# The rows of maxima go to the query stacks from GpSimd's queue instead of ACT's

**Profiler page.** One profiled execution on the slowest core, in us unless ns is written; L12 is line 12 of the kernel. 1 busy time (PEld: TensorE's weight loads), 2 busy tenths in 40 slices (PEclk: granted clock), 3 DMA queues, 4 the chain that ended last, 5 costly groups with the idle time before them and its releaser, 6 DMA issues.

```text
span 1028.5 us, 12134 instructions
## 1 busy us (share of the span) xinstructions
PE 924.0 (90%) x3889; PEld 522.5 (51%) x3889; DVE 649.3 (63%) x1281; ACT 415.8 (40%) x789; POOL 116.7 (11%) x101
## 2 busy tenths in 40 slices
PE   5875889999999879999899888999999997999958
PEld 2534444544666535544656645554655754455425
DVE  4756678883742778885561768887472468788221
ACT  2110236765220326767221134767322034677420
POOL 7022100000220300000220300000022110000000
PEclk9988889999999999999999998999999999999979
DMA  8100287712100177740220058760220037770020
GB/s 273 45 0 1 46 113 88 84 45 83 64 19 1 34 103 97 86 77 4 83 82 1 0 99 105 84 107 3 83 82 1 0 62 111 88 85 11 2 82 21
DMA packets 42827, 63.03 MB, mean 61 GB/s; under 512 B 9704, under 2 KB 28936, under 8 KB 42760
## 3 DMA queue, kind: packets, MB, share of 16 engines
q1 hardware_dynamic: 40992, 61.64, 34.2%
q10 hardware_dynamic: 1416, 0.53, 0.2%
q0 software_dynamic: 352, 0.01, 0.0%
HBM read 25.99 MB, written 2.10 MB: 27 GB/s over the span
## 4 chain that ended last, share of the span: by engine, by line
PE 52%; issue 27%; DVE 7%; DMA 5%; POOL 4%; SPq 3%; ACT 2%; POOLq 0%; DVEq 0%; ACTq 0%
PE PS L1054 22%; PE PS L1207 9%; PE PS L1247 8%; PE PS L1223 8%; DMA QS<-max_rows 3%; SPq L425 2%; POOL rstd L506 2%; PE PS L1320 2%; DVE nat L784 1%; DMA WO<-in_L_xattn_wo 1%; DMA KS<-k_parts 1%; PE PS L1301 1%; DVE neg_max L935 1%; ACT PROB L693 1%; DVE stats L763 1%
## 5 line engine op out<-in xcount | busy, mean ns | idle before, releaser
L935 DVE TENSOR_REDUCE neg_max<-PS 128x1 f32<-128x512 f32 x512 | 323.8, 681 | 65.6 <-PE PS L1207 62.2
L693 ACT ACTIVATE PROB<-PS 128x512 f32<-128x512 f32 x512 | 270.8, 601 | 124.3 <-PE PS L1223 123.2
L1207 PE MATMUL PS<-KS,QS 96*128 96x512 f32 x384 | 177.6, 479 | 21.1 <-DMA QS<-max_rows 9.4
L1223 PE MATMUL PS<-QS,KS 98*128 98x512 f32 x384 | 156.2, 413 | 0.8 <-ACT PROB L693 0.8
L1247 PE MATMUL PS<-PROB,V 128*17 128x512 f32 x1024 | 133.9, 598 | 6.5 <-DMA QS<-max_rows 6.5
L1207 PEld LDWEIGHTS PS<-KS,QS 96*128 96x128 f32 x384 | 75.0, 198 | 112.4 <-DVE neg_max L935 69.1
L506 POOL TENSOR_TENSOR rstd<-var_eps,minus_half 128x2 f32<-128x2 f32 (+1 forms) x40 | 33.5, 839 | 718.8 <-DVE var_eps L773 718.8
L1223 PEld LDWEIGHTS PS<-QS,KS 98*128 98x128 f32 x384 | 74.9, 197 | 20.5 <-ACT PROB L693 8.8
L588 ACT ACTIVATE geluT<-PS 128x512 f32<-128x512 f32 x32 | 19.1, 597 | 128.0 <-PE PS L1054 128.0
L1054 PE MATMUL PS<-actT,W 128*128 128x512 f32 x128 | 58.6, 618 | 1.1 <-ACT actT L625 1.1
L1054 PE MATMUL PS<-W,hT 128*128 128x256 f32 x256 | 56.2, 380 | 3.7 <-DVE hT L885 3.7
(11 more groups left out here) (155 smaller groups left out, 1178.7 us busy)
## 6 DMA issues: line engine op xcount, KB each, us to landing
W<-in_L_xattn_w SPq DMA_DIRECT2D x8, 1024.0 KB, 7.5
QS<-q_parts SPq DMA_DIRECT2D x64, 128.0 KB, 4.7
KS<-k_parts SPq DMA_DIRECT2D x64, 128.0 KB, 4.9
QS<-q_parts SPq DMA_DIRECT2D x64, 64.0 KB, 2.3
KS<-k_parts SPq DMA_DIRECT2D x64, 64.0 KB, 2.3
QS_lent<-q_parts SPq DMA_DIRECT2D x32, 128.0 KB, 4.6
KS_lent<-k_parts SPq DMA_DIRECT2D x32, 128.0 KB, 4.9
x_in<-in_x SPq DMA_DIRECT2D x4, 512.0 KB, 3.6
```

The lines of the kernel that those rows point to most:

```text
L693: act.activation(PROB[:, blk % 2, s % NJ, half, :], PS[:, SCORE_BANK + u % SCORE_BANKS, :], ACT.Exp, scale=KD ** -0.5).then_inc(exped.sem, 1)
L935: nc.vector.tensor_reduce(neg_max[:, g % 2, c:c + 1], PS[:, n % MAX_BANKS, :], AX.X, ALU.max, negate=True).then_inc(max_red.sem, 1)
L1207: pe.matmul(PS[:, n % MAX_BANKS, :], QS[slot][0:ROW_MAX, j, t * P:(t + 1) * P], KS[slot][0:ROW_MAX, j, :], start=True, stop=True).then_inc ...
L1223: pe.matmul(PS[:, SCORE_BANK + u % SCORE_BANKS, :], KS[slot][0:ROWS, j, st * P:(st + 1) * P], QS[slot][0:ROWS, j, :], start=True, stop=Tru ...
```

**Starting point.**

| | before |
|---|---|
| median of 3 runs | 1033.01 us (1031.96 to 1035.9) |
| profiled execution | 1030.19 us, span 1028.5 us |
| PE busy | 924.0 us (90%) |
| DVE busy | 649.3 us (63%) |
| ACT busy | 415.8 us (40%) |
| GpSimd (POOL) busy | 116.7 us (11%) |
| issues of `max_rows`, ACT | 32, of 16 KB |

**Task.**

```python
q = jnp.einsum('btd,mdhk->mbhtk', n1, mha_wq) + mha_bq[:, None, :, None, :]
kk = jnp.einsum('btd,mdhk->mbhtk', n1, mha_wk) + mha_bk[:, None, :, None, :]
v = jnp.einsum('btd,mdhk->mbhtk', n1, mha_wv) + mha_bv[:, None, :, None, :]
scores = jnp.einsum('mbhtk,mbhsk->mbhts', q, kk) / jnp.sqrt(jnp.float32(KD))
attn = jax.nn.softmax(scores, axis=-1)
ctx = jnp.einsum('mbhts,mbhsk->mbthk', attn, v)
```

**Patch.**

`stack_max` moves from ACT's program to GpSimd's. GpSimd waits for the copied maxima and, from the fifth round on, for the scores that last read the slot. The first transfer stands ahead of the residual sum `res`, the other seven behind it.

```diff
@@ gpsimd, batch_row
                 pool.wait_ge(lent_ones.sem, lent_ones.at(b, 1))
 
+                def stack_max(r):
+
+                    if r >= RING:
+                        pool.wait_ge(scored.sem, scored.at(b, 2 * PER_ROUND * (r + 1 - RING)))
+                        pool.sem_inc(pool_carrier, 1)
+                    pool.wait_ge(max_copied.sem, max_copied.at(b, r + 1))
+                    pool.sem_inc(pool_carrier, 1)
+                    dst = QS[r % RING][ROW_MAX:ROWS, :, :].bitcast(F32)
+                    pool.dma_start(dst.rearrange("a j (n c) -> a (j n) c", c=P), max_rows[:, r % 2, :]).then_inc(max_stacked[r % 2].sem, 16)
+
+                stack_max(0)
                 pool.wait_ge(mix_bo_made.sem, mix_bo_made.at(b, 1))
                 nc.gpsimd.tensor_tensor(res[:, :, :], emb[:, :, :], wide(mix_bo), ALU.add).then_inc(res2_made.sem, 1)
+                for r in range(1, HT):
+                    stack_max(r)
                 if after is not None:
                     roots(after, 0)
                 roots(b, 4)
@@ scalar, batch_row
-                def stack_max(r):
-
-                    act.wait_ge(max_copied.sem, max_copied.at(b, r + 1))
-                    dst = QS[r % RING][ROW_MAX:ROWS, :, :].bitcast(F32)
-                    act.dma_start(dst.rearrange("a j (n c) -> a (j n) c", c=P), max_rows[:, r % 2, :]).then_inc(max_stacked[r % 2].sem, 16)
-
                 copy_values(2)
-                stack_max(0)
                 copy_values(3)
                 for s in range(STEPS + PER_ROUND):
                     r, i = s // PER_ROUND, s % PER_ROUND
-                    if i == PER_ROUND - 2 and r + 1 < HT:
-                        stack_max(r + 1)
```

**Effect.** The edit hardly moved the run time (+0.43%).

The changed kernel takes 1036.49 us in the median of 12 runs, the kernel before 1032.18 us in 12 runs beside it: ratio 1.0043, 95% interval 1.0023 to 1.0064, so 4.3 us slower. The profiled execution after took 1038.19 us, with a span of 1036.1 us; that of before had a span of 1028.5 us. The difference of the two spans, 7.6 us, is larger than that of the medians: executions of one kernel differ by several us (the 12 of the kernel before go from 1028.14 to 1035.9).

A forecast was written before the change was run, and what follows sets the result against it. TensorE was taken to set the pace in the eight rounds of each batch row. 6 us for the first rounds' transfers plus 8 us for the other 24 gave +14 us: 1047 us, range 1030 to 1072.

The forecast's parts named there:

- The step that failed: In the rounds, a transfer from GpSimd lands 0.5 to 1 us later than from ACT, counted from the copy.
- The first term: The 8 or so transfers of the first rounds cost 0.8 us more each, 6 us.
- The second term: The other 24 transfers, with little slack left, cost 0.35 us each, 8 us.
- can start up to 0.28 us earlier: GpSimd, idle in the rounds, can start a transfer up to 0.28 us earlier than ACT did.
- taking 20 us of issuing from ACT frees nothing: In the rounds, removing 32 issues of 0.62 us from ACT, about 20 us, ends no wait and brings about nothing.

**Why the prediction was wrong.**

**The direction was right, the size was not.** Slower was forecast, 1047 us, and 1036.49 us was measured against 1032.18: 4.3 us more (ratio 1.0043, interval 1.0023 to 1.0064) instead of 14. At 0.43% it is within 0.5% of before, which had been given 0.25, and slower by more had been given 0.63.

**The main cause of the outcome.** TensorE sets the pace of the rounds, and it waits longer for the maxima: its idle time in the rounds went from 17.0 to 23.0 us in the two profiled executions. The loss goes with GpSimd's queue in rounds 3 to 8: with these transfers alone at GpSimd the kernel has a ratio of 1.0049 (1.0017 to 1.0081), with the first two rounds alone there 1.0011 (0.9993 to 1.0029). Within rounds 3 to 8 the traces put it in the fourth and sixth: from one copy of maxima to the next, these two take 103.9 to 104.9 us in all four batch rows in every kernel whose ACT issues there (seven of them, the kernel before included), and 106.2 to 111.5 us in the four where GpSimd does. With the two given back to ACT, and all others left to GpSimd, they take 104.3 us. But that kernel's ratio is still 1.0026 (1.0009 to 1.0042), and these two transfers alone at GpSimd were not tried, so how much of the 4.3 us they hold is open. So is what sets these rounds apart. The sixth falls among the next row's loads: in the kernel before its transfer landed 3.26 to 3.68 us after the issue in the first three rows and 2.16 us in the last, which has no next row. The fourth is no more crowded than the fifth (DMA share 0.72 in both, second row), where nothing was lost.

**The step that failed: a transfer from GpSimd "lands 0.5 to 1 us later than from ACT, counted from the copy", and the lateness is time lost, but for a little slack.** The 14 us were the sum of two terms got from it: the first was far too large, and the second gave each transfer a cost that most did not have. To the last packet, the transfers of the first round came 1.03 us later in the mean, those of the other seven only 0.03 to 0.47 us, in the two profiled executions; and what was late was in part within slack or handed back.

**The first term: the 8 transfers of the first rounds "cost 0.8 us more each, 6 us".** It was too large. In the profiled execution idle time in the first two rounds went from 14.6 to 19.3 us, which looks near; but in a kernel that left these rounds as before it was 17.7 us. And such a wait is partly handed back. With only the first transfer of a row moved to GpSimd, its four waits grew from 9.4 to 13.3 us and the time did not change (1.0000, 0.9979 to 1.0021): the second transfer landed sooner after its issue, 2.66 us instead of 3.35, and was waited for less. With both first transfers moved alone the ratio was 1.0011 (0.9993 to 1.0029). Whether these rounds cost up to 3 us or nothing is open; 6 us lies outside the interval.

**The second term: "of the other 24, with little slack left, I put 0.35 us each, 8 us".** As a sum it may be not far off: with these alone moved, 5 us were lost (1.8 to 8.4). As a cost of each it was wrong. Sixteen of the 24 lost nothing: behind the transfers of rounds 3, 5 and 7 TensorE has no idle time before or after, since the 0.1 to 0.4 us by which they land later is within the slack, and in round 8 GpSimd starts only 0.03 us later than ACT and TensorE's weight load waits 0.24 us in each row, 0.25 before. The other eight added 1.2 us of idle time in the profiled execution (from 2.5 to 3.7 us); in three other kernels with GpSimd there the idle time was 5.4 to 5.5 us, and in each of these one wait of 1.8 to 2.0 us was followed by a fall of the clock, the matmul going from 0.40 to 0.63 us and the stretch from 13.96 us before to between 16.18 and 17.95.

**GpSimd "can start up to 0.28 us earlier".** It started 0.41 us later in steady rounds, 0.96 us behind the copy's start against 0.55, and in the mean 0.79 us later in the first round and 0.65 in the second. Its queue had been ready 0.67 us before the issue began.

**But the late start is not enough.** Three kernels let ACT issue late behind an unneeded copy: the first transfer 0.66 us later (1.0012), the first two (0.9999), the fourth and sixth 0.74 us later, beyond GpSimd's start (0.9994). None is slower by more than its uncertainty. With GpSimd at all transfers and the copy itself 0.3 to 0.4 us earlier the loss stayed (1.0043). Nor does GpSimd's next work come late: its first root for the next batch row starts 1.63 us behind the eighth copy, 1.62 before. So the loss needs GpSimd's queue, though no kernel delayed all eight transfers at ACT.

What in the queue is the cause is not shown by a run of its own. ACT's transfer is 32 packets of 512 B and 2 of 4 B, GpSimd's 4 of 4096 B, 28 of 32 B and 16 of 4 B. If each 4 B packet is the notice of one engine, GpSimd's transfer is done only when the slowest of 16 engines has come to it, ACT's when two have.

The Trainium skill, on the page "DMA: Bandwidth & Descriptors", in the section "Why a DMA increments its semaphore by 16 and not by 1", has that on GpSimd's path all 16 engines post their part whatever the shape, on the hardware path only the engines used do. The trace agrees in number, 16 packets of 4 B against 2. A kernel whose ACT transfer goes over 16 engines was not tried.

The packet records bear this reading out in part. In the fourth and sixth rounds, 13 of the 32 transfers that GpSimd issued in four kernels had their last packet 0.18 to 1.42 us behind the last one of 4096 B, that is, behind their data; the three waits with a fall of the clock behind them were of this kind. ACT's last packet there came within 0.01 us of its data. In the other 19 the data itself came last.

**What the removal was worth.** The forecast that taking 20 us of issuing from ACT frees nothing held: in a steady round ACT's next exponential waits 1.04 us for TensorE, 1.03 before.

**What to carry to other kernels.**

A small transfer that the pacing engine waits for is costed round by round: here 16 of the 24 transfers behind the first two rounds had slack and lost nothing, and the longer waits were among the other eight. A wait that the trace shows longer is not yet time lost: move it alone and see whether the next wait shrinks. And a plausible delay in the chain (0.67 us here) is put to the test by giving the old queue a delay of that size; in the rounds where it was tried here that cost nothing that shows, and it was the queue that mattered.

**What was not expected of the hardware.**

A DMA issued by GpSimd began 0.67 us after its queue's last step in front of it, while its arithmetic began at once (0.00 to 0.02 us in the chain of waits before). From the issue to the last packet, GpSimd and ACT are equal when the DMA engines are quiet, 1.70 us each for 16 KB in round 7 (DMA share 0.01). The same 16 KB goes as 34 packets from ACT and as 48 from GpSimd. Issued 0.74 us later into the crowd of round 6, ACT's transfer landed no later behind the copy, 3.60 us against 3.74. Over GpSimd's queue the last packet of a transfer can come 1.42 us behind the last of its data, as in round 6 of the first batch row with rounds 3 to 8 at GpSimd.
